# One-tap convolution pieces and new orders of work on all engines in an audio tower

**Trace summary.** How to read it: one execution, slowest core, us unless ns; L and a number is a source line. 1 busy time by engine, 2 the same in 40 slices (tenths; PEclk the granted TensorE clock), 3 DMA queues, 4 the chain that set the end, 5 groups by cost and what they waited for, 6 DMA issues and landing times.

```text
span 1033.8 us, 35651 instructions
## 1 busy us (share of the span) xinstructions
PE 916.0 (89%) x15878; PEld 536.7 (52%) x15878; DVE 783.2 (76%) x1676; ACT 548.9 (53%) x1010; POOL 142.7 (14%) x93
## 2 busy tenths in 40 slices
PE   4687999999999999999999999999999999998774
PEld 2364646465564646556473646546464655645221
DVE  2657697896969788796969789696978878696732
ACT  1345465655647573664747465564747466365321
POOL 2101111211111111200111121111111110110100
PEclk9799999999999999999999999999999999899956
DMA  3000151413225151423315142332515142232442
GB/s 132 22 3 2 31 157 33 139 52 100 76 63 136 33 162 34 113 60 97 100 36 163 33 133 56 97 81 58 140 33 157 37 110 64 81 95 57 120 123 61
DMA packets 68696, 84.73 MB, mean 82 GB/s; under 512 B 18624, under 2 KB 35008, under 8 KB 68544
## 3 DMA queue, kind: packets, MB, share of 16 engines
q1 hardware_dynamic: 68544, 82.47, 29.4%
HBM read 77.87 MB, written 4.59 MB: 80 GB/s over the span
## 4 chain that ended last, share of the span: by engine, by line
PE 61%; DVE 18%; ACT 10%; issue 7%; POOL 2%; DMA 0%; DVEq 0%; SPq 0%; ACTq 0%; POOLq 0%
PE psum L779 9%; PE psum L449 9%; PE psum L418 8%; PE psum L786 6%; DVE hid L1987 4%; PE psum L613 4%; PE psum L628 3%; PE psum L581 3%; PE psum L679 2%; PE psum L717 2%; PE psum L663 2%; POOL x_sum L361 2%; PE psum L707 2%; PE psum L740 2%; ACT XT L1335 2%
## 5 line engine op out<-in xcount | busy, mean ns | idle before, releaser
L1373 ACT ACTIVATE hid<-psum,rest 128x496 f32<-128x496 f32 x256 | 163.2, 678 | 88.9 <-PE psum L779 67.3
L1987 DVE TENSOR_TENSOR hid<-hid,gate_in 128x496 f32<-128x496 f32 x256 | 163.3, 667 | 20.4 <-DMA gate_in<-gate_rows 12.1
L779 PE MATMUL psum<-xnT,w_up 64*128 64x496 f32 x512 | 148.5, 658 | 11.7 <-ACT hid L1373 11.3
L786 PE MATMUL psum<-hid,rest 128*64 128x496 f32 x512 | 136.1, 613 | 6.4 <-DVE hid L1987 4.8
L367 POOL TENSOR_TENSOR st<-st,first 128x8 f32<-128x8 f32 x32 | 58.5, 1828 | 510.8 <-DVE st L1739 510.8
L779 PEld LDWEIGHTS psum<-xnT,w_up 64*128 64x128 f32 x512 | 40.2, 192 | 63.6 <-ACT hid L1373 45.8
L1874 DVE TENSOR_TENSOR Y<-psum,rest 128x512 f32<-128x512 f32 x80 | 55.1, 689 | 20.5 <-PE psum L613 20.5
L1328 ACT COPY X<-psum 128x512 f32<-128x512 f32 x64 | 37.5, 585 | 60.1 <-PE psum L628 60.1
L1771 DVE SCALAR_TENSOR_TENSOR xm<-delta,first,x1T 128x512 f32<-128x512 f32 x96 | 67.6, 745 | 0.0
L1884 DVE COPY sa<-psum 128x128 f32<-128x128 f32 x64 | 18.7, 292 | 62.8 <-PE psum L679 62.8
L613 PEld LDWEIGHTS psum<-X,NA 64*64 64x64 f32 x2560 | 44.7, 134 | 34.2 <-ACT X L1328 23.2
(11 more groups left out here) (207 smaller groups left out, 2005.6 us busy)
## 6 DMA issues: line engine op xcount, KB each, us to landing
gate_in<-gate_rows SPq DMA_DIRECT2D x128, 512.0 KB, 5.3
xin<-in_x SPq DMA_DIRECT2D x16, 512.0 KB, 4.2
out<-y SPq DMA_DIRECT2D x64, 62.0 KB
front<-in_front SPq DMA_DIRECT2D x1, 865.0 KB, 5.7
rest<-in_rest SPq DMA_DIRECT2D x1, 601.0 KB, 6.7
w_up<-in_up SPq DMA_DIRECT2D x1, 512.0 KB, 7.4
gate_rows<-gateT SPq DMA_DIRECT2D x32, 16.0 KB
first<-in_first SPq DMA_DIRECT2D x1, 336.0 KB, 4.2
```

What stands on the lines that cost most here:

```text
L779: mm(filled(bank[4 + a]), w_up[dup[a], e, :], filled(xnT[dup[a], :]), start=True, stop=True).then_inc(S["up_done"], 1)
L786: last = mm(filled(bank[7][dup[a], :]), w_down[:, e, :], filled(hid[:, e % HID_SLOTS, a, :]), start=False, stop=(e == EXPERTS - 1), skip_g ...
L1373: activation(filled(hid[:, e % HID_SLOTS, a, :]), filled(bank[4 + a]), ACT.Gelu, bias=b_up[:, e:e + 1]).then_inc(S["act_done"], 1)
L1987: tt(filled(hid[:, e % HID_SLOTS, a, :]), filled(hid[:, e % HID_SLOTS, a, :]), filled(gate_in[:, e % GATE_SLOTS, a, :]), ALU.mult).then_in ...
```

**Timings so far.**

- time, median of 3 (lowest, highest): 1031.06 us (1030.31, 1032.59)
- the profiled execution: its time, its span: 1035.63 us, 1033.8 us
- TensorE busy (PE): 916.0 us, 89%
- VectorE (DVE), ScalarE (ACT), GpSimd (POOL) busy: 783.2, 548.9, 142.7 us
- share of PE, DVE and ACT in the chain that ended last: 61%, 18%, 10%
- granted TensorE clock, mean: 0.968

**Task.**

```python
h = relu(einsum('blfd,fd,fdk->blk', windows, filt, W) + b_k)       # 8 taps
x = layernorm(h); delta = shifted(x) - x
xr, xw, xk, xv, xa, xg = [x + delta * x_mix[i] for i in range(6)]
r, k, v = xr @ W_r, xk @ W_k, xv @ W_v
w = DECAY_SCALE * sigmoid(tanh(xw @ A_w) @ B_w + b_w)
a = sigmoid(xa @ A_a @ B_a + b_a); g = sigmoid(xg @ A_g) @ B_g
kk = k * k_k / norm(k * k_k); k = k * (1 + (a - 1) * k_a)
S = S * exp(w) - (S kk) (kk a)^T + v k^T;  o = S r                 # per token
h = h + ((groupnorm(o) * gn_w + gn_b + sum(r * k * r_k) * v) * g) @ W_o
xn = layernorm(h) ; gate = softmax over the two best of 8 experts
h = h + sum_e gate[e] * (gelu(xn @ W1[e] + b1[e]) @ W2[e] + b2[e])
```

**Modification.** All 13 taps of the convolution are called one at a time. In the iteration they still stand side by side, so there this alone leaves the order of the instructions as it was; in the opening other calls now stand between them. The lists of TensorE, ScalarE, VectorE and GpSimd are reordered in opening, iteration and closing; the calls themselves stay the same, with the same operands, but four waits are left out and one is added. On GpSimd the normaliser of the attention output now comes ahead of that of the keys. Below are the waits, a part of the opening, and the iterations of three engines; the opening and closing of ScalarE and VectorE and the closing of TensorE are left out.

```diff
@@ waits: TensorE's project_g, ScalarE's rise, VectorE's removal_down, written_hat, key_hat
 def project_g(q):
 pe.wait_ge(S["mix_g"], nth(q, "mix_g"))
 pe.wait_ge(S["a_act"], nth(q, "a_act"))
-pe.wait_ge(S["kk_max"], nth(q, "kk_max"))
 def rise(q):
-act.wait_ge(S["cum_done"], nth(q, "cum_done"))
 def removal_down(q):
 dve.wait_ge(S["incl_ready"], nth(q, "incl_ready"))
-dve.wait_ge(S["kkn_ready"], nth(q, "kkn_ready"))
 def written_hat(q):
-dve.wait_ge(S["bt_ready"], nth(q, "bt_ready"))
 def key_hat(q):
+dve.wait_ge(S["kt_ready"], nth(q, "kt_ready"))
@@ TensorE, opening (a part: the second quad's convolution among the first quad's levels)
 scores(0, 0)
 scores(0, 1)
-hat(0, 0, bh)
+conv(1, 1, range(0, 1))
 scores_n(0)
-conv(1, 1, range(0, 2))
+conv(1, 1, range(1, 2))
+conv(1, 1, range(2, 3))
 level_y(0, 0)
 x_first(0)
-conv(1, 1, range(2, 4))
+conv(1, 1, range(3, 4))
 level_z(0, 0)
-conv(1, 2, range(0, 2))
+conv(1, 2, range(0, 1))
+level_y(0, 1)
 level_t(0, 0)
-level_y(0, 1)
-conv(1, 2, range(2, 5))
+conv(1, 2, range(1, 2))
 level_z(0, 1)
+conv(1, 2, range(2, 3))
 level_y(0, 2)
 level_t(0, 1)
+conv(1, 2, range(3, 4))
+level_z(0, 2)
+conv(1, 2, range(4, 5))
+level_t(0, 2)
+level_y(0, 3)
 ...
@@ TensorE, iteration
 q0, q1, q2, q3, q4 = quads(i)
 turn_x(q0, 0)
 turn_xn(q2)
-level_t(q1, 2)
 turn_x(q0, 1)
 level_y(q1, 3)
+level_t(q1, 2)
 router(q2)
 level_z(q1, 3)
-conv(q0, 0, range(0, 2))
-conv(q0, 0, range(2, 4))
-conv(q0, 1, range(0, 2))
-conv(q0, 1, range(2, 4))
-conv(q0, 2, range(0, 2))
-conv(q0, 2, range(2, 5))
+conv(q0, 0, range(0, 1))
+conv(q0, 0, range(1, 2))
+conv(q0, 0, range(2, 3))
+conv(q0, 0, range(3, 4))
+conv(q0, 1, range(0, 1))
+conv(q0, 1, range(1, 2))
+conv(q0, 1, range(2, 3))
+conv(q0, 1, range(3, 4))
+conv(q0, 2, range(0, 1))
+conv(q0, 2, range(1, 2))
+conv(q0, 2, range(2, 3))
+conv(q0, 2, range(3, 4))
+conv(q0, 2, range(4, 5))
 level_y(q1, 4)
 level_t(q1, 3)
 hat(q1, 0, bh)
 ...
 chunk_o(q1, 2)
 chunk_r(q1, 3)
 chunk_sa(q1, 3)
+chunk_o(q1, 3)
 up(q2, 1)
-chunk_o(q1, 3)
 if i == 0:
     late_weights()
+project_wa(q0)
 read_and_bias(q0, q2)
-project_wa(q0)
 project_wk(q0)
 up(q2, 2)
+down(q2, 0)
 norms(q0)
-down(q2, 0)
+up(q2, 3)
+project_v(q0)
 project_g(q0)
-project_v(q0)
-up(q2, 3)
+up(q2, 4)
+turn_inverse_norms(q0)
+head_norm(q1)
+up(q2, 5)
 down(q2, 1)
-turn_inverse_norms(q0)
+down(q2, 2)
 projections_3(q0)
-up(q2, 4)
-down(q2, 2)
-head_norm(q1)
 down(q2, 3)
-up(q2, 5)
 scores(q0, 0)
 scores(q0, 1)
 up(q2, 6)
-down(q2, 4)
 scores_n(q0)
 out_proj(q1)
 level_y(q0, 0)
 x_first(q0)
-down(q2, 5)
+down(q2, 4)
 level_z(q0, 0)
 up(q2, 7)
 level_y(q0, 1)
 level_t(q0, 0)
+down(q2, 5)
+level_z(q0, 1)
 down(q2, 6)
-level_z(q0, 1)
+level_y(q0, 2)
 down(q2, 7)
-level_y(q0, 2)
 level_t(q0, 1)
 turn_ffn(q2)
 level_z(q0, 2)
@@ ScalarE, iteration
 q0, q1, q2, q3, q4 = quads(i)
 move_x(q0)
+move_t(q1, 2)
 move_z(q1, 3)
-gate_tanh(q2)
+seat(q1, 0, ACT.Exp)
 move_sum(q0)
 tokens(q0, 0)
+gate_tanh(q2)
 tokens(q0, 1)
 move_t(q1, 3)
 move_hat(q1, 0, bh_tm)
 move_h(q0)
+move_r(q1, 0)
 move_z(q1, 4)
-move_r(q1, 0)
 move_hat(q1, 1, kh_tm)
 square(q0, sq1, cent1, "ln1")
 move_r(q1, 1)
 move_gates(q2)
+seat(q1, 1, ACT.Gelu)
 move_r(q1, 2)
+move_x1(q0)
 gelu(q2, 0)
-move_x1(q0)
+move_r(q1, 3)
 gelu(q2, 1)
-move_r(q1, 3)
 move_o(q1)
 gelu(q2, 2)
+gelu(q2, 3)
 if i == 0:
     late_weights()
 projected_1(q0)
-gelu(q2, 3)
+projected_a(q0)
 projected_r(q0)
+square(q1, sq_g, cent_g, "gn")
 projected_w(q0)
 square_k(q0)
-square(q1, sq_g, cent_g, "gn")
-projected_k(q0)
-projected_a(q0)
 gelu(q2, 4)
 gelu(q2, 5)
+projected_k(q0)
+gelu(q2, 6)
+gelu(q2, 7)
+projected_v(q0)
 projected_g(q0, 0)
 projected_g(q0, 1)
-projected_v(q0)
-gelu(q2, 6)
-gelu(q2, 7)
-decay(q0)
-seat(q0, 0, ACT.Exp)
-rise(q0)
 gelu(q2, 8)
 gelu(q2, 9)
+decay(q0)
+rise(q0)
+gelu(q2, 10)
+head_affine(q1)
 move_g(q0)
-head_affine(q1)
-seat(q0, 1, ACT.Gelu)
-gelu(q2, 10)
 gelu(q2, 11)
 gelu(q2, 12)
 gelu(q2, 13)
 move_first(q0)
 move_z(q0, 0)
+square(q1, sq2, cent2, "ln2")
+move_t(q0, 0)
 gelu(q2, 14)
 gelu(q2, 15)
-move_t(q0, 0)
-square(q1, sq2, cent2, "ln2")
 move_z(q0, 1)
 move_ffn(q2)
 move_t(q0, 1)
 move_z(q0, 2)
 ffn_affine(q1)
-move_t(q0, 2)
@@ VectorE, iteration
 q0, q1, q2, q3, q4 = quads(i)
-finish(q3)
 move_x(q0)
-bonus_keys(q1)
-key_hat(q1)
 mask_y(q1, 3)
 top_experts(q2)
 add_sum(q0)
 ...
 variance(q0, sq1, st1, "ln1", LN_EPS)
 decay_state(q1, 0)
 move_sa(q1, 1)
-head_bonus(q1)
 new_state(q1, 1)
 normalise(q0)
+head_bonus(q1)
 decay_state(q1, 1)
 move_sa(q1, 2)
 new_state(q1, 2)
 token_steps(q0)
 move_sa(q1, 3)
-mix(q0, M_R)
 mix(q0, M_W)
 mix(q0, M_A)
+mix(q0, M_R)
+centre(q1, o_tm, cent_g, st_g, "gn", "o_ready")
 mix(q0, M_K)
-centre(q1, o_tm, cent_g, st_g, "gn", "o_ready")
 mix(q0, M_G)
 weigh(q2, 0)
+weigh(q2, 1)
+variance(q1, sq_g, st_g, "gn", GN_EPS)
 mix(q0, M_V)
-weigh(q2, 1)
+key_factor(q0)
 key_norms(q0)
 if i == 0:
     build_bases()
 decay_scan(q0)
 weigh(q2, 2)
-variance(q1, sq_g, st_g, "gn", GN_EPS)
+head_finish(q1)
+spread_inverse_norms(q0)
 weigh(q2, 3)
-spread_inverse_norms(q0)
-key_factor(q0)
 weigh(q2, 4)
+weigh(q2, 5)
 new_keys(q0)
-weigh(q2, 5)
 removal_keys(q0)
-head_finish(q1)
+weigh(q2, 6)
 written_keys(q0)
-weigh(q2, 6)
+reading_down(q0)
 weigh(q2, 7)
-reading_down(q0)
+removal_down(q0)
 written_up(q0)
-removal_down(q0)
 keys_up(q0)
 head_out(q1)
-weigh(q2, 8)
-weigh(q2, 9)
 head_gate(q1)
 mask(q0, 0)
 mask(q0, 1)
 first_step(q0)
+weigh(q2, 8)
+weigh(q2, 9)
+mask_y(q0, 0)
 weigh(q2, 10)
+add_residual(q1)
 weigh(q2, 11)
-mask_y(q0, 0)
-add_residual(q1)
+centre(q1, h2, cent2, st2, "ln2", "h2_ready")
+mask_y(q0, 1)
 weigh(q2, 12)
 weigh(q2, 13)
-centre(q1, h2, cent2, st2, "ln2", "h2_ready")
-mask_y(q0, 1)
+variance(q1, sq2, st2, "ln2", LN_EPS ** 2, 1.0 + LN_EPS)
 weigh(q2, 14)
 weigh(q2, 15)
-variance(q1, sq2, st2, "ln2", LN_EPS ** 2, 1.0 + LN_EPS)
 written_hat(q0)
+key_hat(q0)
 mask_y(q0, 2)
 ln2_finish(q1)
+finish(q2)
+bonus_keys(q0)
```

More of the change, by code:

```diff
@@ L798, in opening @@
                 turn_x(0, 1)
[L799 to L804, removed]
+                conv(0, 0, range(0, 1))
+                conv(0, 0, range(1, 2))
+                conv(0, 0, range(2, 3))
+                conv(0, 0, range(3, 4))
+                conv(0, 1, range(0, 1))
+                conv(0, 1, range(1, 2))
+                conv(0, 1, range(2, 3))
+                conv(0, 1, range(3, 4))
+                conv(0, 2, range(0, 1))
+                conv(0, 2, range(1, 2))
+                conv(0, 2, range(2, 3))
+                conv(0, 2, range(3, 4))
+                conv(0, 2, range(4, 5))
                 turn_h(0)
@@ L875, in opening @@
                 level_y(1, 0)
+                turn_x(2, 0)
                 x_first(1)
-                turn_x(2, 0)
+                turn_x(2, 1)
                 level_z(1, 0)
-                turn_x(2, 1)
                 level_y(1, 1)
                 level_t(1, 0)
+                conv(2, 0, range(0, 1))
+                conv(2, 0, range(1, 2))
+                conv(2, 0, range(2, 3))
                 level_z(1, 1)
-                conv(2, 0, range(0, 2))
+                conv(2, 0, range(3, 4))
+                conv(2, 1, range(0, 1))
                 level_y(1, 2)
+                turn_xn(0)
                 level_t(1, 1)
-                conv(2, 0, range(2, 4))
-                conv(2, 1, range(0, 2))
+                conv(2, 1, range(1, 2))
+                router(0)
                 level_z(1, 2)
-                conv(2, 1, range(2, 4))
-                turn_xn(0)
+                conv(2, 1, range(2, 3))
+                conv(2, 1, range(3, 4))
                 level_t(1, 2)
                 level_y(1, 3)
-                router(0)
-                conv(2, 2, range(0, 2))
+                conv(2, 2, range(0, 1))
+                conv(2, 2, range(1, 2))
+                conv(2, 2, range(2, 3))
                 level_z(1, 3)
-                conv(2, 2, range(2, 5))
+                conv(2, 2, range(3, 4))
+                conv(2, 2, range(4, 5))
                 level_y(1, 4)
@@ L920, in opening @@
                 chunk_sa(1, 3)
+                up(0, 2)
                 chunk_o(1, 3)
-                up(0, 1)
+                read_and_bias(2, 0)
                 project_wa(2)
-                read_and_bias(2, 0)
+                up(0, 3)
                 project_wk(2)
-                up(0, 2)
                 down(0, 0)
                 norms(2)
-                up(0, 3)
+                up(0, 4)
+                project_v(2)
                 project_g(2)
-                project_v(2)
+                up(0, 5)
+                turn_inverse_norms(2)
                 down(0, 1)
-                up(0, 4)
-                turn_inverse_norms(2)
-                head_norm(1)
                 down(0, 2)
                 projections_3(2)
+                head_norm(1)
+                scores(2, 0)
                 down(0, 3)
-                up(0, 5)
-                scores(2, 0)
+                up(0, 6)
                 scores(2, 1)
```

(147 more changed lines are left out.)

353 lines of the change are left out of this document (171 added, 182 removed).

**Outcome.** The edit cost 0.89% of the run time.

The kernel became slower: 1041.16 us (median of 7, 1038.72 to 1043.97) where the kernel before took 1032.59 us (median of 7, 1025.29 to 1035.8). The ratio is 1.0089, with a 95% interval of 1.006 to 1.0119. The kernel before, timed again seven times on each of two later occasions, had medians of 1029.76 and 1027.96 us; the changed kernel was not timed again, so the loss may be somewhat more than 8.6 us. The profiled execution took 1039.46 us, with a span of 1037.7 us.

What follows compares the result with a forecast made beforehand. TensorE was taken to bound the kernel, busy 56.2 of 60 us, so only idle time could be won. A net 0.2 us an iteration, 2.5 us over twelve, plus perhaps 2 us in the opening gave 1026.5 us, range 1014 to 1037.

Steps and rivals of the forecast that it cites:

- the later gelus: VectorE between the mixes and the scores: in the slower case, they push everything behind them together with the late key mix.
- The decay projection's wait of 0.66 us for the tanh: Second decay projection on TensorE: reading projection and expert bias now stand between and cover the 0.66 us wait for ScalarE.
- the late key mix: VectorE, mix for the keys behind the centring of the output: ends about 549.8, some 0.4 us after its projection started before.
- The fourth chunk's output: Last chunk's output now precedes an expert matmul that covered its 0.29 us copy: about 0.4 us exposed.
- Gains elsewhere: In the iteration, masks ahead of two weighings and a transpose covering a mask outweigh the losses: 0.2 us net an iteration.
- The two further table loads: ScalarE, two more loads of 1.28 us an iteration: fall where it idles, one before the third chunk's copy; little expected.
- The rival: VectorE nearly without gaps: late key mix and later gelus push everything behind, 0.5 us an iteration lost, 1037 us; slower 0.30.
- The opening gains 2 us, the closing is even: One-tap convolution pieces among the opening's levels cover perhaps 2 us; the closing is taken as even.

**Why the prediction was wrong.**

The kernel was 0.9% slower, and the main cause is the place of one transpose at the joint between two iterations: 0.42 of the 0.93 us that an iteration lost, the largest part that any run shows, though less than half. In the changed kernel TensorE does the third level's transpose (of the blockwise inverse) behind the second input transpose and the next level product, no longer between the two input transposes, where it filled the gap that VectorE's copy leaves. That gap is now a wait of 0.35 us, and the convolution starts 3.26 us after the second input transpose instead of 2.90: before, it waited only for GpSimd's sum of the input, now TensorE's own calls come last. With that transpose and ScalarE's copy of it alone put back, the twelve iterations took 715.92 us instead of 720.95; the kernel before took 709.82. The second cause is the mix for the keys, which VectorE now does behind the centring of the attention output: alone put back it gave 717.60 us, 0.28 us an iteration. The changed order of all engines from the attention scores to the end of the iteration cost 0.06 to 0.09 us. These add up to 0.76 to 0.79 of 0.93 us, but each was measured alone, and that they add is shown only for the first two and only as far as the norms of the keys. The rest is open; the order of GpSimd's two normalisers, the waits that were left out and the later gelus were measured in no run that tells their price.

Point by point:

- *The decay projection's wait of 0.66 us for the tanh is covered.* Right: it was gone. But the late key mix, which the prediction put at some 0.4 us later, made a wait of 0.72 us in its place, and counted from the fourth chunk's copy the projection started 0.47 us later. The mechanism and the size were right.
- *The fourth chunk's output, now ahead of an expert matmul, shows about 0.4 us of wait.* It was 0.48 us.
- *Gains elsewhere outweigh this: masks ahead of two weighings, a transpose that covers a mask; 0.2 us net an iteration.* This is the step that failed. The three terms with a price, 0.66 us won and twice 0.4 lost, make a loss of 0.14 us; the forecast of a gain stood on the gains elsewhere, some 0.34 us that no row priced. Measured, an iteration lost 0.93 us. The level transpose does cover VectorE's mask in its new place, where TensorE had waited 0.39 us, but it was taken from a gap that it had covered just as well, and its own copy on ScalarE came late for the next product (0.19 us). Counted on both sides it is a loss of 0.42 us. And the masks ahead of two weighings only move VectorE's work: from the last input of the scores to the first mask the time fell from 2.97 to 2.06 us, from there to the end of the last weighing it grew from 10.14 to 12.07, since two weighings and a variance now lie in it. With the old order there put back an iteration took 0.06 to 0.09 us less: no gain, and a small loss.
- *The two further table loads an iteration fall where ScalarE idles and cost little.* Right: with them taken out again ScalarE was 32 us less busy and the twelve iterations took 720.85 us. The load ahead of the third chunk's copy only shortened ScalarE's idle time there, from 2.32 to 0.81 us.
- *The rival, that the late key mix pushes everything behind it, 0.5 us an iteration and 1037 us.* Right in direction; the loss was larger, and its main part lay elsewhere. The mix by itself was worth 0.28 us, about half of the 0.5: a down projection set ahead of the keys' norms waits 0.40 us for a weighing anyway. The later gelus had no run of their own.
- *The opening gains 2 us, the closing is even.* The two profiles show 3.2 and 4.1 us less, but in the profile before the granted clock was down for 3.4 us longer in the opening and for 14 us longer in the closing. Executions of like mean clock are a fairer pair. At 0.976 to 0.978 the span of the kernel before was 1025.0 to 1027.4 us (eight executions, of later occasions), that of the changed kernel 1036.9 to 1039.2 (three). Their medians, 1026.2 and 1037.7 us, differ by 11.5 us, and the twelve iterations by 11.1. So the opening, one-tap pieces among its first levels and all, and the closing gave nothing that can be shown, and no run tests the pieces alone.

The Trainium skill, PSUM — Partial Sum Buffer, section Engine vs sequencer instructions, says that matmuls start and complete in program order. The trace agrees: at the joint the level transpose, whose input ScalarE had finished copying 0.7 us before, did not pass the input transpose that waited 0.35 us. The Trainium skill, ScalarE: Activation LUTs, section What ACT_TABLE_LOAD costs, gives 1283 ns for a load, as here (1.28 us), and about 2.66 us for every switch with the drain. Here, from the timeline of ScalarE in the kernel after,

```profile
482.08 1.28 ACT L1256 ACT_TABLE_LOAD   x1
483.38 0.20 ACT L1256 ACTIVATE table_seat<-table_seat 128x1 f32<-128x1 f32 x1
```

the dummy activation starts 1.30 us after the load does, and the load 0.02 us after the copy ahead of it has ended. So the trace shows no such drain, and the measured 1.3 us decide.

**What to carry to other kernels.**

When every engine works a fixed list, read a moved call twice: what it covers where it goes, and what it covered where it stood; 0.66 us of transpose moved by two calls cost 5 us over twelve iterations. Moving calls behind others can shift a wait and not remove it, as the key mix did, so judge a new order by one full turn of the loop, from a mark to the same mark, and not by the wait that went away. Lists that were changed together can't always be put back one engine at a time: with the normalisers' order back on GpSimd and VectorE and TensorE's list left new, an iteration took 62.6 us at full clock and 64.1 in the mean, worse than with all old (59.15) or all new (60.08).

**What the runs showed of the hardware that was not expected.**

The granted clock differs between executions of the same code, and here by as much as the loss: seven executions of the kernel before, on one occasion, had spans of 1022.9 to 1032.4 us, with mean clocks from 0.980 down to 0.972. The opening of the kernel after and that of the run with fewer table loads have the same instructions, but in the latter the clock fell three times more to 1.2 GHz, for 3.4 us each, at 44.8, 82.3 and 89.2 us. The stretch in the kernel after, then in that run:

```profile
45.00:105.00 60.00, 48.42 (x1134) 33.51 (x1132) 41.91 (x79) 23.29 (x44) 7.97 (x5) 1.00 0.04 11
```

```profile
45.00:105.00 60.00, 50.68 (x1085) 33.56 (x1085) 40.73 (x77) 22.28 (x42) 6.32 (x4) 0.92 0.02 4
```

The clock is 0.92 instead of 1.00, and the fourth convolution sum comes at 169.03 instead of 165.99 us. Five of the nine kernels made from the changed one had these same three falls in their profiles, at the same places within 1 us, and four had none of them, though the code up to there is the same. Ahead of such a fall TensorE works with the gaps of the opening, 11.6 of these 60 us idle in the run without falls. The twelve iterations, in which TensorE is busy for 55 to 56 of 60 us, kept 1.00 in both and agree within 0.1 us. In the run with the normalisers alone put back, where TensorE stands 3 us once an iteration, the clock fell in most iterations too: those took 63.9 to 65.3 us and the three without a fall 62.6 to 62.9. In the run with the joint, the key mix and the normalisers put back but not VectorE's finishing, where it stands 2.6 us, four of the twelve had one fall of 3.4 us each and took 62.8 us, the others 61.6 to 62.0. So a wait of some length can cost more than itself, here 1.2 us more for a fall, and differences of 3 us between single runs of this kernel say nothing unless they are read between marks in a stretch whose clock is the same.
